# The expert attention's inputs and gates made inside the first cross-attention layer

### Which function is being tuned?

```python
x = x + _L0_xattn_ref(_layernorm(x), ctx_1024, ctx_1024, w_q, b_q, w_k, b_k, w_v, b_v, w_o, b_o)   # 16 heads of 16
x = x + _L0_ffn_ref(_layernorm(x), q_w, k_w, v_w, o_w, sel_v_w, sel_o_w, route_scale)              # 8 heads x 8 experts
...
def _get_sel_gate(x, w, route_scale):
    logits = jnp.einsum('bsd,ed->bse', x, w)          # 64 columns for values, 64 for outputs
    probs = jax.nn.sigmoid(logits.reshape(b, s, H, E))
    vals, idx = jax.lax.top_k(probs, 2)
    ...
```

### What was edited?

The stage `expert_inputs` is gone. Its work for a batch is done within the first cross-attention, four steps behind the batch's scores (the gates' logits five behind), with two buffers of each instead of four, and with the logits and the turned rows in halves of the PSUM bank that the heads' outputs use. The order of a step is new on all engines; the drain has six steps instead of four. The first head's weight split goes into steps 2 to 5 (ACT) and into these and the drain's steps (POOL). The first FFN expert's weights are no longer loaded and split in `route`, but at the start of `expert_ffn`, through its two staging buffers.

```diff
-        BEHIND, AHEAD = 4, 2
+        BEHIND, AHEAD = 4 if masked else 6, 2
@@ sync
+            def store_inputs(b, u):
+                sp.wait_ge(xl_done, b + 1)
+                sp.dma_start(xs_dram[bass.ds(b, 1)]..., xs[u][:].bitcast(F32)).then_inc(xs_out[u], 16)
...
+                sp.dma_start(raw[:], hw_dram[0]).then_inc(raw_in, 16)
...
+                with sp.Fori(2, NB // 2 - 1) as k:
+                    for u in range(2):
+                        load(k, u)
+                        store_inputs(k * 2 + u - 4, u)
...
@@ tensor
+            def turn_inputs(b, u):
+                pe.wait_ge(rows_ready, b + 1)
+                if later(b, 1):
+                    pe.wait_ge(e_done, b)
+                pe.wait_ge(oT_ready, min(b + 4, NB) if isinstance(b, int) else b + 4)
+                for c in range(KC):
+                    ins = nc.tensor.transpose(psA_h[:, KC + c, :], rows[u][:, c * P:(c + 1) * P], ident)
+                ins.then_inc(rows_turned, 1)
+            def select(b, u):
+                pe.wait_ge(xl_done, b + 1)
...
+                        ins = nc.tensor.matmul(psL, xs[u][:, px, c, :], ws[:, pw, c, :], ...)
...
             def step(i, par):
-                do(turn, i, par, -1, 1)
-                do(turn_tokens, i, par, 1)
                 do(scores, i, par, 0, 0, NQ)
                 do(turn, i, par, -1, 0)
+                do(turn_tokens, i, par, 1)
+                do(select, i, par, -5)
                 do(turn, i, par, -1, 3)
+                do(keys, i, par, 1)
+                do(turn, i, par, -1, 2)
                 do(queries, i, par, 1)
-                do(turn, i, par, -1, 2)
-                do(keys, i, par, 1)
                 do(heads, i, par, -1)
                 do(values, i, par, 1)
                 do(output, i, par, -1)
+                do(turn_inputs, i, par, -4)
+                do(turn, i, par, 0, 1)
@@ scalar
             def step(i, par):
-                do(copy_xT, i, par, 1)
+                if isinstance(i, int) and 2 <= i < 6:
+                    act.wait_ge(raw_in, 16)
+                    for g in (2 * i - 4, 2 * i - 3):
+                        nc.scalar.activation(W0[0][:, piece(g)], raw[:, piece(g)], ACT.Copy).then_inc(w0h_done, 1)
                 do(copy_pT, i, par, -1, 1)
                 do(exponentials, i, par, 0, 0)
+                do(sigmoid_part, i, par, -5)
+                do(copy_xT, i, par, 1)
+                do(exponentials, i, par, 0, 1)
                 do(copy_pT, i, par, -1, 3)
-                do(exponentials, i, par, 0, 1)
                 do(exponentials, i, par, 0, 2)
                 do(copy_oT, i, par, -1)
+                do(exponentials, i, par, 0, 3)
                 do(copy_q, i, par, 1)
-                do(exponentials, i, par, 0, 3)
+                do(parts, i, par, -4)
@@ gpsimd
-                    do(normalise, i, par, -1, 3)
                     do(normalise, i, par, -1, 2)
                     do(normalise, i, par, 0, 1)
+                    do(add_bias, i, par, 1)
+                    do(deviation, i, par, -3)
                     do(normalise, i, par, 0, 0)
+                    do(low, i, par, -4)
+                    do(normalise, i, par, 0, 3)
@@ vector
             def step(i, par):
+                do(normalise, i, par, 1)
+                do(copy_v, i, par, 0)
+                do(add_output, i, par, -2)
                 do(reciprocal, i, par, -1, 3)
+                do(square_of, i, par, -3)
                 do(maximum, i, par, 0, 0)
+                do(reciprocal, i, par, -1, 2)
+                do(maximum, i, par, 0, 3)
                 do(maximum, i, par, 0, 1)
+                do(maximum, i, par, 0, 2)
                 do(copy_pT, i, par, -1, 0)
-                do(maximum, i, par, 0, 2)
-                do(maximum, i, par, 0, 3)
+                do(mean_of, i, par, -2)
+                do(normalise_inputs, i, par, -4)
+                do(one_more, i, par, -5)
                 do(copy_pT, i, par, -1, 2)
+                do(copy_k, i, par, 1)
+                do(reciprocal, i, par, 0, 1)
+                do(variance_of, i, par, -3)
                 do(reciprocal, i, par, 0, 0)
-                do(reciprocal, i, par, 0, 1)
-                do(mean_of, i, par, -2)
-                do(normalise, i, par, 2)
-                do(copy_k, i, par, 1)
-                do(reciprocal, i, par, 0, 2)
-                do(square_of, i, par, -2)
-                do(copy_v, i, par, 1)
-                do(variance_of, i, par, -2)
-                do(add_output, i, par, -1)
@@ expert_ffn
-            load_piece(1, 0)
-            load_piece(1, 1)
+            load_piece(0, 0)
+            load_piece(0, 1)
+            for q in range(2, NP):
+                sp.wait_ge(wl_done, q - 1)
+                load_piece(0, q)
...
-            act.sem_inc(wh_done, NP)
+            for q in range(NP):
+                split_high(q, q, 0)
             high(0, 0)
```

More of the change, by code:

```diff
@@ L31, in row, with cross_attention @@
     return x[:, bass.ds(b, 1), :].rearrange("p o d -> p (o d)")
-def cross_attention(nc, layer, X, mv, rstd, expo, const, xw, xb, bvo, mneg, ctxT_dram, keep):
+def cross_attention(nc, layer, X, mv, rstd, expo, const, xw, xb, bvo, mneg, ctxT_dram, keep, following):
     n = f"x{layer}_"
     masked = layer == 1
+    if not masked:
+        selw, gate, xs_dram, xg, raw, W0, hw_dram = following
     ident, parity = const["ident"], const["parity"]
@@ L99, in cross_attention, with piece @@
         eps_added, rstd_done = sem("eps_added"), sem("rstd_done")
+        if not masked:
+            NL = 2 * SH * SE
+            rows, xf = [sb(f"rows{u}", [P, D]) for u in range(2)], [sb(f"xf{u}", [P, KC, T]) for u in range(2)]
+            xs = [sb(f"xs{u}", [P, 2, KC, T], F32R) for u in range(2)]
+            ex, ws = [sb(f"ex{u}", [P, NL]) for u in range(2)], sb("ws", [P, 2, KC, NL], F32R)
+            wh_done, ws_done = sem("wh_done"), sem("ws_done")
+            rows_ready, rows_turned, x_copied, xl_done = sem("rows_ready"), sem("rows_turned"), sem("x_copied"), sem("xl_done")
+            l_done, e_done, g_done = sem("l_done"), sem("e_done"), sem("g_done")
+            raw_in, w0h_done, w0l_done = sem("raw_in"), sem("w0h_done"), sem("w0l_done")
+            xs_out, xg_in = [sem(f"xs_out{u}") for u in range(2)], [sem(f"xg_in{u}") for u in range(2)]
+            psL = psA[:, KC * T:KC * T + NL]
+        def piece(g):
+            return slice(g * PIECE, (g + 1) * PIECE)
         block = ctx.enter_context(nc.Block())
-        BEHIND, AHEAD = 4, 2
+        BEHIND, AHEAD = 4 if masked else 6, 2
         def steps(eng, step):
@@ L130, in load @@
                 sp.dma_start(cT[u][:], ctxT_dram[bass.ds(k * 2 + u + 2, 1)].rearrange("o p c t -> p (o c) t")).then_inc(ctx_in[u], 16)
-            with sp.Fori(0, NB // 2 - 1) as k:
-                for u in range(2):
-                    load(k, u)
+            def store_inputs(b, u):
+                sp.wait_ge(xl_done, b + 1)
+                sp.dma_start(xs_dram[bass.ds(b, 1)].rearrange("o p l c t -> p (o l) c t"), xs[u][:].bitcast(F32)).then_inc(xs_out[u], 16)
+            if masked:
+                with sp.Fori(0, NB // 2 - 1) as k:
+                    for u in range(2):
+                        load(k, u)
+            else:
+                sp.dma_start(raw[:], hw_dram[0]).then_inc(raw_in, 16)
+                with sp.Fori(0, 2) as k:
+                    for u in range(2):
+                        load(k, u)
+                with sp.Fori(2, NB // 2 - 1) as k:
+                    for u in range(2):
+                        load(k, u)
+                        store_inputs(k * 2 + u - 4, u)
+                for u in range(2):
+                    sp.wait_ge(xs_out[u], 16 * GB)
+                for u in range(2):
+                    sp.dma_start(xg[u][:].bitcast(F32), xs_dram[u * GB:(u + 1) * GB].rearrange("b p l c t -> p b l c t")).then_inc(xg_in[u], 16)
+                for b in range(NB - 6, NB):
+                    store_inputs(b, b % 2)
+                for u in range(2):
+                    sp.wait_ge(xs_out[u], 16 * (NB // 2))
+                sp.wait_ge(raw_in, 16)
+                for u in range(2):
+                    sp.wait_ge(xg_in[u], 16)
         @block.tensor
@@ L197, in heads @@
             def heads(b, u):
+                if not masked and later(b, 4):
+                    pe.wait_ge(e_done, b - 3)
                 for q in range(NQ):
@@ L216, in output @@
                 ins.then_inc(o_done, 1)
+            def turn_inputs(b, u):
[8 more added lines that the diff above has]
+                pe.wait_ge(xl_done, b + 1)
+                if not later(b, 1):
+                    pe.wait_ge(ws_done, 1)
+                k = 0
+                for px, pw in PARTS:
+                    for c in range(KC):
+                        ins = nc.tensor.matmul(psL, xs[u][:, px, c, :], ws[:, pw, c, :], start=(k == 0), stop=(k == len(PARTS) * KC - 1))
+                        k += 1
```

(103 more changed lines are left out.)

172 lines of the change are left out of this document (22 added, 150 removed).

### Where does the old version spend its time?

How to read it: one execution, slowest core, us unless ns; L and a number is a source line. 1 busy time by engine, 2 the same in 40 slices (tenths; PEclk the granted TensorE clock), 3 DMA queues, 4 the chain that set the end, 5 groups by cost and what they waited for, 6 DMA issues and landing times. The chain is left out here.

```text
span 3134.3 us, 70066 instructions
## 1 busy us (share of the span) xinstructions
PE 2922.7 (93%) x18532; PEld 2474.2 (79%) x18532; DVE 2249.0 (72%) x6266; ACT 1717.4 (55%) x6325; POOL 1470.1 (47%) x1836
## 2 busy tenths in 40 slices
PE   5999799999999999999999999997999858999995
PEld 4777678888888888888888888885777656999995
DVE  5888578777777787777777787775999755555562
ACT  4888544444444444444444444444888722666662
POOL 3666534444444443444444434444555512666674
PEclk9999689999999999999999999998999958999998
DMA  2000412112222221112222221122000031333333
GB/s 90 15 15 12 150 68 74 60 64 74 75 74 74 74 74 67 62 70 74 74 74 75 74 72 60 66 74 84 14 13 13 7 134 46 81 80 77 86 68 78
DMA packets 111216, 205.51 MB, mean 66 GB/s; under 512 B 10321, under 2 KB 41298, under 8 KB 110290
## 3 DMA queue, kind: packets, MB, share of 16 engines
q1 hardware_dynamic: 90690, 173.88, 16.3%
q0 software_dynamic: 15360, 20.98, 4.2%
q10 hardware_dynamic: 5008, 8.91, 0.9%
HBM read 138.72 MB, written 31.46 MB: 54 GB/s over the span
## 5 line engine op out<-in xcount | busy, mean ns | idle before, releaser
L1015 DVE SCALAR_TENSOR_TENSOR X<-ea_psE,ea_gn,X 128x256 f32<-128x256 f32 x1536 | 613.8, 477 | 66.3 <-PE ea_psE L1095 46.3
L929 POOL TENSOR_TENSOR raw<-raw 128x128 f32<-128x128 f32 x256 | 145.8, 570 | 672.4 <-DVE raw L995 672.4
L995 DVE SCALAR_TENSOR_TENSOR raw<-ea_psE,ea_G,raw 128x128 f32<-128x128 f32 x1536 | 441.0, 344 | 27.9 <-PE ea_psE L1067 25.3
L1067 PE MATMUL ea_psE<-W,xs 128*128 128x512 f32 x1536 | 410.0, 407 | 0.0
L1067 PE MATMUL ea_psE<-ea_W,xs 128*128 128x512 f32 x1536 | 407.7, 405 | 0.0
L266 ACT ACTIVATE x_pr<-x_psS,x_nm 128x128 f32<-128x128 f32 x1024 | 367.4, 411 | 58.4 <-DVE x_nm L389 58.4
L313 POOL TENSOR_TENSOR x_pr<-x_pr,x_rr 128x512 f32<-128x512 f32 x256 | 270.3, 1066 | 245.1 <-DVE x_rr L393 244.8
L1095 PE MATMUL ea_psE<-W,ea_cs 128*128 128x512 f32 x1536 | 379.8, 400 | 0.0
L1095 PE MATMUL ea_psE<-ea_W,ea_cs 128*128 128x512 f32 x1536 | 379.8, 400 | 0.0
L1095 PEld LDWEIGHTS ea_psE<-W,ea_cs 128*128 128x128 f32 x1536 | 281.0, 188 | 64.2
L1095 PEld LDWEIGHTS ea_psE<-ea_W,ea_cs 128*128 128x128 f32 x1536 | 281.0, 188 | 64.1
(11 more groups left out here) (197 smaller groups left out, 5883.6 us busy)
## 6 DMA issues: line engine op xcount, KB each, us to landing
xs<-xs_dram SPq DMA_DIRECT2D x66, 1024.0 KB, 5.7
ea_stage<-in_hw SPq DMA_DIRECT2D x64, 288.0 KB, 5.5
ea_W<-ea_split SPq DMA_DIRECT2D x64, 288.0 KB, 2.6
W<-ea_split SPq DMA_DIRECT2D x64, 288.0 KB, 2.6
ff_stage<-in_fw SPq DMA_DIRECT2D x28, 512.0 KB, 4.2
x_cT<-in_ctxT SPq DMA_DIRECT2D x64, 128.0 KB, 2.0
xs_dram<-ei_xs SPq DMA_DIRECT2D x32, 256.0 KB, 2.0
X<-in_x SPq DMA_DIRECT2D x4, 1024.0 KB, 12.0
```

The costliest lines, as they stand in the source:

```text
L929: nc.gpsimd.tensor_tensor(vv[b], va[b][0], va[b][1], ALU.add).then_inc(v_done, 1)
L995: ins = nc.vector.scalar_tensor_tensor(out=acc, in0=src, scalar=w, in1=acc, op0=ALU.mult, op1=ALU.add)
L1015: nc.vector.scalar_tensor_tensor(out=xb, in0=src, scalar=gn[:, b, 2 * j + e:2 * j + e + 1], in1=xb, op0=ALU.mult, op1=ALU.add).then_inc(ad ...
L1067: ins = nc.tensor.matmul(out, xs[u][:, b, px, c, :], W[s][pw][:, col:col + 512], start=(k == 0), stop=(k == len(PARTS) * KC - 1))
```

### How fast was the old version?

| | before |
|---|---|
| busy share of the span | PE 93%, PEld 79%, DVE 72%, ACT 55%, POOL 47% |
| stage of inputs, ACT: two copies and one exponential a batch (32 of each) | 12.8, 12.9 and 9.2 us |
| stage of inputs, DVE: normalise, add one (32 of each) | 19.1 and 15.0 us |
| stage of inputs, POOL: low part (32); weight split (8) | 23.3 and 11.1 us |
| stage of inputs, granted clock of TensorE | 0.50 in every stretch from 340 to 404 us |
| stage of inputs, one batch of PE's work, start to start, where it doesn't wait | 1.62 us |

### What did the forecast say?

The prediction took a loop through scores, maximum and ScalarE's exponentials to bound each cross-attention step; stage -66, steps +15, drain +8, weight split +3, FFN less routing +3 gave -37 us: 3097 us, range 3075 to 3119.

### What happened to the run time?

Change in run time: -0.42%.

The changed kernel takes 3120.22 us (median of 6, 3115.91 to 3124.6), the kernel before beside it 3133.31 us (median of 6, 3132.32 to 3135.86). The ratio is 0.9958 [0.9945, 0.997]: 13.1 us faster. The sign is as forecast, but the time lies above the forecast range (3075 to 3119), and the gain is about a third of the 37 us forecast. The profiled execution took 3122.24 us.

The account below looks back on a forecast made before the run.

Parts of the forecast that it names:

- The sign: Whole kernel: faster by over 0.2% at chance 0.90, within 0.2% at 0.03, slower by over 0.2% at 0.07.
- the longer steps: First cross-attention: a step grows from 8.97 to 9.5 us, 0.5 us more in 30 steps, 15 us.
- The stage's price: Between last deviation and first gate link: removing the stage with its two block boundaries saves about 66 us.
- The first step of the forecast that failed: First cross-attention step: scores, maximum and ScalarE's list to the last exponential set it; query copy behind gives 9.5 us.
- PE's and ScalarE's loads: First cross-attention step with the inputs' work: 9.1 us of work on PE and 8.8 us on ScalarE, without waits.
- The second: Drain of the first cross-attention: longer by the chain from rows to gates and the last store, about 8 us.
- the block boundary that the forecast meant the drain to give back: Before expert attention: one of the stage's two boundaries, counted in the 66 us removed, returned by the drain.
- The weight split in steps 2 to 5: First cross-attention, early steps: splitting the weights there costs ScalarE some 3 us.
- The FFN's start: FFN: four weight pieces through two buffers stand before the split, making it 7 us later.
- the routing gives back: Routing: transfers 2 MB less, so some 4 us come back.
- The strongest counter-case: First cross-attention: waits between full engines' lists stretch steps to 11 us, 60 us in all; kernel about 3142 us.

### Why was the prediction right or wrong?

The main cause of the small gain: the new order of the step lengthens each step from 8.99 to 9.90 us, 28.3 us over 31 steps, and the drain takes back 21.2 us, out of the 66.4 us that the removed stage had cost. The forecast had 15 us for the longer steps and 3 for the weight split in them, and 8 for the drain: the steps came 10.3 us above it and the drain 13.2, together 23.5 of the 23.9 us by which the gain fell short. With the inputs' work left out of the changed kernel and the order kept, the 31 steps still took 306.87 us (307.05 with the work, 278.78 before). So the inputs' work is not what makes the step longer; its order is.

**The stage's price was right.** The forecast took away 66 us; the span from the last deviation to the first gate link was 66.4 us.

**The first step of the forecast that failed: the loop that sets a step.** The forecast said that ScalarE's list of exponentials sets the step, and that the copy of the queries behind the last exponential would make it 9.5 us: 15 us in all. In the step of before two loops ended almost together: PE's matmuls of the next scores waited last for the exponential, their weight loads last for VectorE's addition of the output (idle 0.22 and 0.42 us). The first is the one that the forecast followed. The second goes from the scores over VectorE's maxima, its copy of quarter 0 of the turned probabilities (PE turns them in four quarters), PE's turn of quarter 2, the copy of that, the heads, the output and the addition. The change lengthened this one: the copy stands behind four maxima instead of two, and the keys now stand ahead of the turn, which comes 4.50 us behind the scores instead of 3.17. The heads come 1.02 us later, and from there to the next scores nothing changes (3.89 us, before 3.90).

Moving that copy of quarter 0 behind four maxima in the kernel before, and nothing else, made its 31 steps 22.35 us longer and the kernel 21.7 us slower. There the copy of the queries kept its place ahead of the last exponential. In the changed kernel this query copy, which the forecast blamed, ended 0.18 us ahead of VectorE's addition in the step read (206.12 and 206.30 us): the weight loads of the next scores waited last for the copy, their matmuls for the addition. It comes late with the heads itself, since it stands behind ScalarE's copy of the heads' output, for which ScalarE was idle 0.28 us in the kernel without the inputs' work. No run moved the query copy alone. With PE's multiplication of the queries ahead of the keys again, the copy still behind the last exponential, the kernel took 3129.32 us, 5.7 us faster than before and so slower than the change.

In the changed kernel the copy of quarter 0 ends at 200.90 us in the step read, and the keys, begun at 200.13, fill PE up to the turn at 201.09, so both hold it; the keys had waited 0.38 us for ScalarE's first exponentials, and 1.08 us in the kernel without the inputs' work. That the copy's place is enough for four fifths of the loss is shown in the kernel before; what moving it alone in the changed kernel would bring is open, since the keys would still stand there. The last 5.9 us of the steps' 28.3 are not assigned.

**PE's and ScalarE's loads were about right.** The forecast had 9.1 us of PE's work in a step and 8.8 of ScalarE's; the windows after give 36.98 and 34.65 us in 40, which is 9.2 and 8.6 us of a step of 9.94. They told what a step can't go under. They didn't tell what it would take.

**The old order is not free either.** With the old order on all engines and the inputs' work put in, the kernel took 3110.71 us, 25.7 us faster than the kernel before. Its 31 steps are 8.0 us shorter than the change's, but 20.3 us longer than before. By the trace VectorE's two new entries delay the addition of the output, which begins 1.85 us behind the output's matmuls instead of 1.34, and PE's list has grown to 38.50 busy us in 40; which of the two sets the 9.65 us was not tested. So of the 28.3 us, 8.0 would have been saved by the best order tried here. Whether one goes under 9.65 us a step with the work in it was not tried.

**The second: the drain was mis-sized, 8 us forecast, 21.2 measured.** The forecast saw one chain behind the last batch. In fact the last four batches go through such a chain one after the other, 4.16 us from one to the next, with TensorE's granted clock at 0.51 (the lower of its two levels): the six matmuls of a batch's logits take 1.54 us there, 0.87 us in the steps at a granted clock of 1.00. The 21.2 us also hold 5.45 us between the last gate and the gate link in which no engine works, the block boundary that the forecast meant the drain to give back; without it the chain is 15.75 us longer, so with the boundary or without it 8 us were too few. Without the inputs' work the drain took 30.0 us, about 10 less. Putting the drain's logits into another bank, with the next batch's work ahead in the lists, brought it from 40.2 to 39.0 us; taking GpSimd's weight pieces out of it as well, to 35.9, at the price of 5.6 us in the early steps that took them over. So the shared bank was only one of several limits.

**The small terms.** The weight split in steps 2 to 5 was put at 3 us; two steps are longer than their neighbours (10.71 and 10.30 us), about 1.2 us in all, and without the inputs' work these two take 9.91 and 9.97 us with the same split, as the later ones do. The FFN's start costs 6.5 us (7 forecast), and the routing gives back 7.9 (4 forecast). The strongest counter-case, steps stretched by waits between the lists, was the right kind of trouble; its 11 us a step was too much, 9.94 came.

The Trainium skill, Perfetto Trace Analysis, section Optimization Strategy, says that a kernel whose regimes are limited by different engines may gain from interleaving them. Here PE was the busiest engine in both regimes, 36.97 of 40 us in the cross-attention and 54.11 of the 66 us from 335 to 401 us in the stage, there at a granted clock of 0.50, so no run here tests that rule. What the runs show is the price of interleaving: a stage of 66.4 us went, and 13.1 us were kept.

### What carries over to other kernels?

Before a stage is folded into a loop, follow the loop of the host step across all engines and name every path that ends within some tenths of a microsecond of the last one, since a new order on the engines' lists can lengthen the one nobody looked at. Price the order apart from the work: the first steps of the loop, which hold none of the new work yet, already show the new step time (9.8 to 10.0 us here, against 9.0 to 9.2 in the old order). And price the drain by the batches that go through it one behind the other, at the clock that the drain will have, not by one chain.

### What did the runs show of the hardware that was not expected?

A VectorE addition of one to a 128x128 tile took 1.41 us instead of 0.23 where GpSimd had begun a 1.40 us subtraction 0.07 us earlier; both ended within 0.1 us of each other. In the run without GpSimd's piece there, the same addition took 0.23 us. A normalisation of 128x256 on VectorE took 0.87 us in the drain of the changed kernel, beside a GpSimd subtraction of 0.72 us that began with it, and 0.40 us in the steps of the kernel with the old order.

The Trainium skill, SBUF — State Buffer, section Who interferes with whom, says that VectorE and GpSimd share a pair of ports that one instruction holds to its end while the other waits, and that forms like tensor_scalar can take it. The 1.41 us beside the 1.40 us piece agree with that.
